# The second normalisation of the mixing stage made by GpSimd instead of ScalarE

**Profile.** One profiled execution on the slowest core, in us unless ns is written; L12 is line 12 of the kernel. 1 busy time (PEld: TensorE's weight loads), 2 busy tenths in 40 slices (PEclk: granted clock), 3 DMA queues, 4 the chain that ended last, 5 costly groups with the idle time before them and its releaser, 6 DMA issues. The chain is left out here.

```text
span 6026.5 us, 100884 instructions
## 1 busy us (share of the span) xinstructions
PE 4246.1 (70%) x18159; PEld 3160.1 (52%) x18160; DVE 3797.7 (63%) x8500; ACT 2870.0 (48%) x8563; POOL 3285.7 (55%) x3436
## 2 busy tenths in 40 slices
PE   0112677777777777777777777777777765999990
PEld 0112555555555555555555555555555543888880
DVE  8996688887777887777666666666666661000002
ACT  8311355555555555556555555555555451333330
POOL 0000277777777777777777777777777714000006
PEclk9856788887888888879888888888888856999995
DMA  2001333333333333334444444444444303555554
GB/s 108 0 0 62 103 107 107 107 107 106 105 105 105 102 104 104 104 101 108 111 110 109 110 110 110 110 110 110 110 110 110 101 20 127 180 189 179 188 176 130
DMA packets 297604, 656.75 MB, mean 109 GB/s; under 512 B 60488, under 2 KB 164750, under 8 KB 296200
## 3 DMA queue, kind: packets, MB, share of 16 engines
q0 software_dynamic: 164544, 456.15, 27.9%
q1 hardware_dynamic: 132680, 196.73, 9.8%
HBM read 590.99 MB, written 61.65 MB: 108 GB/s over the span
## 5 line engine op out<-in xcount | busy, mean ns | idle before, releaser
L854 POOL DMA_INDIRECT edges_rows<-h_table,edges_idx x3232 | 3090.7, 956 | 1046.8 <-issue 813.0
L965 PE MATMUL edges_sums<-edges_rows,edges_hot 128*128 128x260 f32 x6464 | 2111.9, 482 | 5.6 <-DVE all_acc L1067 3.5
L1067 DVE TENSOR_TENSOR all_acc<-all_acc,edges_sums 128x260 f32 x3232 | 1368.2, 423 | 699.9 <-issue 504.0
L965 PEld LDWEIGHTS edges_sums<-edges_rows,edges_hot 128*128 128x128 f32 x6464 | 1445.3, 235 | 274.1 <-DVE all_acc L1067 6.5
L936 PE MATMUL edges_found<-all_pieces,edges_hot_t 128*128 x3232 | 566.3, 185 | 656.7 <-issue 380.2
L874 ACT ACTIVATE edges_rows<-edges_z_edge 128x16 f32<-128x16 f32 x808 | 174.2, 216 | 1793.2 <-DVE edges_z_edge L996 1793.2
L1003 DVE TENSOR_TENSOR edges_rows<-edges_rows,edges_weight 128x1024 f32<-128x1024 f32 x808 | 981.1, 1214 | 61.9 <-issue 61.6
L882 ACT ACTIVATE edges_away<-all_row_bf,all_less_target 128x128 bf16<-128x128 bf16 x3232 | 1019.8, 386 | 0.0
L936 PEld LDWEIGHTS edges_found<-all_pieces,edges_hot_t 128*128 128x128 bf16 x3232 | 310.3, 98 | 1019.9 <-issue 1008.9
L926 PE MATMUL edges_turned_hot<-all_ident,edges_hot 128*128 128x128 f32 x3232 | 593.2, 314 | 293.2 <-ACT edges_hot_t L870 247.0
L926 PEld LDWEIGHTS edges_turned_hot<-all_ident,edges_hot 128*128 128x128 f32 x3232 | 452.2, 166 | 562.4 <-ACT edges_hot L886 381.5
(11 more groups left out here) (205 smaller groups left out, 2555.0 us busy)
## 6 DMA issues: line engine op xcount, KB each, us to landing
ffn_w<-in_L_ffn_W SPq DMA_DIRECT2D x112, 1024.0 KB, 7.3
edges_rows<-h_table,edges_idx POOLq DMA_INDIRECT x3232
slot_rows<-sort_zeros SPq DMA_DIRECT2D x8, 1792.0 KB, 22.6
ffn_xs<-slot_rows SPq DMA_DIRECT2D x56, 256.0 KB, 2.8
result_rows<-all_acc SPq DMA_DIRECT2D x56, 256.0 KB, 2.5
h_table<-all_acc SPq DMA_DIRECT2D x14, 910.0 KB, 5.6
all_keys<-in_x SPq DMA_DIRECT2D x48, 128.0 KB, 2.1
all_acc<-in_x SPq DMA_DIRECT2D x6, 896.0 KB, 10.9
```

The costliest lines, as they stand in the source:

```text
L854: nc.gpsimd.indirect_dma_start(out=rows[:, u, j, :], out_offset=None, in_=table, in_offset=bass.IndirectOffsetOnAxis(ap=idx[:, u, j:j + 1] ...
L965: nc.tensor.matmul(sums[j][:], hot[:, u % R, j, :], rows[:, u, j, :], start=True, stop=True).then_inc(summed, 1)
L1067: v.tensor_tensor(a, a, sums[j][:], ALU.add).then_inc(added, 1)
```

**Old kernel.**

| What | us |
|---|---|
| median of 3 runs | 6027.93 (6026.38 to 6028.98) |
| profiled execution | 6028.37 |
| its span | 6026.5 |
| busy in the span: PE / PEld / DVE / ACT / POOL | 4246.1 / 3160.1 / 3797.7 / 2870.0 / 3285.7 |
| the first and the last tile's L1359 start at | 4843.8 and 4909.5 |
| busy in the 20 us from 4860: PE / DVE / ACT / POOL | 18.85 / 18.11 / 18.91 / 0 |
| granted TensorE clock there, as a share of full speed | 0.50 |

**Task.**

```python
x = x + gnn(layernorm(x), edge_index, ...)          # 6250 nodes of 256 values
u = layernorm(x)                                     # first normalisation: router, `un` in the kernel
logits = u @ Wr + br
top_p, top_idx = top_k(softmax(logits), 2)
xn = (u - mean(u)) * rsqrt(var(u) + 1e-5)            # second normalisation: what the experts get
h = gelu((xn * ln_g[e] + ln_b[e]) @ W1[e] + b1[e])
y = h @ W2[e] + b2[e]
x = x + u + sum over the two experts of weight * y
```

**Patch.** The second of ScalarE's two instructions per tile is taken out, and GpSimd makes the same rows with a `tensor_scalar` (multiply, then add), one tile at a time, as each group's factors are made. VectorE gets one more wait, ahead of `add_bias`, which overwrites the rows that GpSimd reads.

```diff
             @block.gpsimd
             def _(pool):
+                for n in range(NB):
+                    if n % CH == 0:
+                        pool.wait_ge(scales_made, n // CH + 1)
+                    nc.gpsimd.tensor_scalar(k.acc[:, NB + n, 0:D], k.acc[:, n, 0:D], rstd2[:, n:n + 1], off2[:, n:n + 1],
+                                            ALU.mult, ALU.add).then_inc(xn_made, 1)
                 pool.wait_ge(xn_made, NB)
                 pool.wait_ge(slots_made, 1)
...
+                dve.wait_ge(xn_made, NB)
                 over_tiles(dve, add_bias)
...
                     nc.scalar.activation(un[:, n % 2], k.acc[:, n, 0:D], ACT.Identity, scale=rstd[:, n:n + 1],
                                          bias=off[:, n:n + 1]).then_inc(normed, 1)
-                    nc.scalar.activation(k.acc[:, NB + n, 0:D], k.acc[:, n, 0:D], ACT.Identity,
-                                         scale=rstd2[:, n:n + 1], bias=off2[:, n:n + 1]).then_inc(xn_made, 1)
```

**Predicted.** The prediction took the end of mixing to hang on GpSimd's scatters, which wait for slots from VectorE's chain after the last scores. Sum: 6028 − 4 (ScalarE) + 7 (VectorE) = 6031 us, range 6020 to 6048.

**Outcome.** New time over old: 0.9985, so close to no change.

The changed kernel takes 6019.2 us (6015.25 to 6022.18) where the kernel before takes 6028.06 us (6023.6 to 6035.63), 20 runs each: a ratio of 0.9985, 95% interval 0.9978 to 0.9992. It is 8.9 us faster; the profiled executions are 6019.2 and 6028.37 us.

The account below looks back on a forecast made before the run.

Parts of the forecast that it names:

- ScalarE's relief: In mixing, 49 instructions (29.2 us) leave ScalarE; most becomes idle time, the last two groups bring back 4 us.
- VectorE sets the rhythm of the first groups: In mixing's first groups, VectorE makes one group's factors about every 9.5 us, so ScalarE's saved time mostly turns idle.
- TensorE takes over: In mixing's last two groups, TensorE, busy 18.85 us of 20, gives transposes little faster: 4 us gained instead of 7.
- VectorE's cost: In mixing, VectorE's instructions with two SBUF inputs may wait while GpSimd reads: 7 us lost in five groups.
- three meetings of 0.5 us in every group: In mixing, three of GpSimd's seven instructions per group hold VectorE up by 0.5 us each, 1.5 us a group.
- GpSimd keeps up: In mixing, GpSimd's instruction takes 0.3 to 1.0 us, so seven fit in 9.5 us and rows are ready before 4940.70.
- the time between the last score and the slots: At mixing's end, VectorE's chain of 28.4 us from the last scores' reading to the slots; only the last score's time counts.

**Why the prediction was wrong.**

The prediction added two terms, both inside the mixing stage: 4 us gained from ScalarE's relief and 7 us lost because VectorE's instructions wait while GpSimd reads. That gave 6031 us, slightly slower. The kernel became 8.9 us faster (6028.06 to 6019.2 us), 0.8 us below the predicted range of 6020 to 6048. The change stayed within 0.2%, which had been given 0.72, but it went the other way and for a reason that the prediction does not contain.

**The main cause lies at the start of the program, where the prediction did not look: its sum put that at nothing.** In the traces a configuration instruction stands ahead of GpSimd's first `iota`, ahead of `partition_all_reduce`, and ahead of the first of the new `tensor_scalar`; none stands between the iotas or between the new instructions. We read this as one set of code for `iota` and `tensor_scalar` and another for `partition_all_reduce`. Before, the program asked for the iota's code first and for the other code last, and its first iota did not start until 7.85 us. The new instruction makes the program ask for the iota's code last, at 4814.3 us, where idle time hides it. The first iota then starts at 1.08 us, and everything behind it 6.8 us earlier. With only one tile of 49 moved to GpSimd the kernel took 6019.7 us. With all 49 moved and one more `partition_all_reduce` put into the expert stage the first iota went back to 7.67 us and the kernel to 6026.35 us. So what counts is which code the program asks for last, and not how much work is moved.

The Trainium skill says in "GPSIMD Engine Reference", 2.1 Instruction dispatch, that the first call to freshly loaded code pays about 6 us with no visible instruction. This case's traces agree in kind: 5.9 us from configuration to instruction for the `partition_all_reduce` that was put into the expert stage, and 6.9 us (0.8 to 7.67) to 7.0 us at the start, somewhat more than the page's figure. That the code outlives an execution, so that the next one finds it there, is the reading that fits all five traces: a slow start where the program's last configuration was the reduction's (the kernel before, the changed kernel with the reduction added, the kernel with the second normalisation left out), a fast one where it was the iota's (the changed kernel, one tile moved). How it comes to be there when an execution begins was not observed itself. Nor do the runs tell "asked for last" from "an odd number of configurations": as the two sets alternate, the fast kernels have three and the slow ones two or four.

**The row was there.** The group of the first iota said "7.4 <-issue 7.4", 7.4 us of idle time without a named cause, ahead of an instruction on which the whole program waits. The prediction took its duration from this row (0.55 us for 512 elements) and passed over its idle time.

**ScalarE's relief was said to be worth 4 us; it is worth 2.8.** With the second normalisation left out, and nobody making it, mixing took 112.4 us instead of 115.2. The mechanism was right in the main: VectorE sets the rhythm of the first groups, and 2.1 of the 2.8 us come at the end, from VectorE's wait for the last group's square root on. The other 0.7 us come earlier: in four groups before, VectorE's wait for the square root, 0.44 to 0.57 us before, fell to 0.29. At the end TensorE takes over, as feared. These lines of ScalarE's timeline after the change show it; from a group's third tile on its tiles come every 1.17 us instead of 1.25, and each copy waits for the transposes:

```profile
4887.26 0.60 ACT L1363 ACTIVATE all_less_target<-all_acc,mix_off,mix_rstd 128x256 f32<-128x256 f32 x1
4888.16 0.37 ACT L1370 COPY all_less_target<-mix_turned_u 128x256 f32<-128x256 f32 x1 [0.30 <-PE mix_turned_u L1413]
4888.43 0.60 ACT L1363 ACTIVATE all_less_target<-all_acc,mix_off,mix_rstd 128x256 f32<-128x256 f32 x1
```

**VectorE's cost was said to be 7 us; it is 1.2.** This was the term that was mis-sized most. With GpSimd making the rows mixing took 113.6 us, with nobody making them 112.4. The wait exists, but it is short: in each of five groups GpSimd's seven instructions lengthen the second large addition from 2.02 to at most 2.27 us and the rest hardly at all, and five times 0.25 us is the 1.2. In most meetings it is GpSimd that waits, up to 2.4 us for an instruction that takes 0.55 us alone, and GpSimd has time: it still idles about 2.5 us ahead of each of the first groups. The forecast put three meetings of 0.5 us in every group on VectorE (1.5 us in each of five groups, rounded down from 7.5 to 7 us) and none on GpSimd. The Trainium skill ("SBUF — State Buffer", "Who interferes with whom") says that a VectorE instruction with two SBUF inputs and a GpSimd instruction that reads SBUF block each other: the one that comes second waits. The trace agrees, with 2.27 against 2.02 us for VectorE's addition and 2.3 to 2.4 against 0.55 us for GpSimd's instruction.

**What held:** GpSimd keeps up (0.55 us alone, within the 0.3 to 1.0 us assumed), so the rows are ready long before the slots; and the time between the last score and the slots stayed at 28.4 us. Inside mixing the change gains 1.6 us, so with the 6.8 us at the start 8.4 of the 8.9 us are accounted for. The remaining half microsecond is less than the spread of the runs. With the measured sizes the prediction's own two terms give 6028 − 2.8 + 1.2 = 6026.4 us, inside its range, and the changed kernel with the slow start put back took 6026.35. It is the missing 6.8 us that take the time out of the range.

**What to carry to other kernels.**

Before sizing a change on GpSimd, list its configuration instructions in order: where a change of code was paid in the open here, it cost 5.9 to 7.0 us, and whether the first one of the program was paid depended on which code the program asked for last. Here a single cheap instruction of the right kind in an idle stretch of GpSimd moved that price off the path; an instruction of the other kind, put last, brought it back. And read the idle time of the first instructions of a program: "issue" without a name, ahead of something that everything waits for, is a term of the sum.

**What the runs showed of the hardware that was not expected.**

- A change late in a program altered its first microseconds: the first iota starts at 1.08 us (whole change, one tile moved) or at 7.67 to 7.85 us (the three other kernels), by what GpSimd was last configured for, 950 us or more before the end.
- Where GpSimd and VectorE read SBUF at the same time, GpSimd bore most of the waiting: its 49 instructions took 44.3 us instead of 27 (49 × 0.55), while the stage grew by 1.2 us through VectorE.
